# Two silus by tanh, and the copies of the relative products moved from ScalarE to VectorE

**Trace summary.** How to read it: one execution, slowest core, us unless ns; L and a number is a source line. 1 busy time by engine, 2 the same in 40 slices (tenths; PEclk the granted TensorE clock), 3 DMA queues, 4 the chain that set the end, 5 groups by cost and what they waited for, 6 DMA issues and landing times.

```text
span 496.7 us, 16840 instructions
## 1 busy us (share of the span) xinstructions
PE 401.9 (81%) x6431; PEld 316.4 (64%) x6431; DVE 379.9 (76%) x999; ACT 377.8 (76%) x765; POOL 339.3 (68%) x432
## 2 busy tenths in 40 slices
PE   3413777998898996989799987988899999998884
PEld 1102555777677684777567775867767676777663
DVE  6798488797679697887679697976688787979742
ACT  2203897989789996889588987887698989888850
POOL 5464547568495968786766958786587868686454
PEclk9999999999899999999899999999799999999995
DMA  6586654367744453467743453668535353535200
GB/s 174 141 157 143 164 155 130 107 199 168 165 113 129 114 177 113 147 178 164 164 122 95 111 167 107 176 164 180 120 110 144 93 168 104 163 97 143 63 13 16
DMA packets 93197, 66.53 MB, mean 134 GB/s; under 512 B 4988, under 2 KB 92862, under 8 KB 93118
## 3 DMA queue, kind: packets, MB, share of 16 engines
q1 hardware_dynamic: 93118, 65.47, 49.9%
HBM read 42.25 MB, written 23.21 MB: 132 GB/s over the span
## 4 chain that ended last, share of the span: by engine, by line
PE 36%; ACT 21%; DMA 13%; issue 13%; POOL 8%; DVE 6%; SPq 3%; DVEq 0%; POOLq 0%; ACTq 0%
PE p_t L1111 10%; ACT pT L717 8%; PE p_pv L1213 8%; DMA d_skew<-d_rows 7%; ACT lrow L709 7%; PE p_rv L1236 4%; DMA win<-d_skew 4%; PE p_s L1185 4%; PE p_m L1275 2%; PE p_m L1288 2%; PE p_m L1111 2%; POOL d_rows L565 2%; DVE lrow L936 1%; ACT pv_sb L791 1%; PE p_m L1149 1%
## 5 line engine op out<-in xcount | busy, mean ns | idle before, releaser
L936 DVE CUSTOM_DVE_ANT_1 lrow<-p_s,win 128x512 f32<-128x512 f32 x240 | 161.2, 672 | 79.6 <-PE p_s L1185 72.3
L709 ACT ACTIVATE lrow<-lrow,mins 128x512 f32<-128x512 f32 x256 | 188.8, 738 | 2.2 <-DVE mins L936 2.2
L1111 PE MATMUL p_t<-ident,lrow 128*128 128x128 f32 x1024 | 159.5, 278 | 29.7 <-ACT pT L717 26.0
L717 ACT ACTIVATE pT<-p_t 128x512 f32<-128x512 f32 x256 | 156.0, 610 | 1.4 <-PE p_t L1111 1.4
L1111 PEld LDWEIGHTS p_t<-ident,lrow 128*128 128x128 f32 x1024 | 117.8, 142 | 57.8 <-issue 32.1
L1185 PE MATMUL p_s<-k_st,q_st 96*128 96x128 bf16 (+1 forms) x640 | 100.7, 256 | 9.2 <-DMA k_st<-d_parts 4.9
L565 POOL TENSOR_TENSOR d_rows<-d_rows,steps 128x512 f32<-128x512 f32 x64 | 82.1, 1283 | 5.0
L562 POOL TENSOR_TENSOR steps<-band,d_rows 128x512 f32<-128x512 f32 x64 | 69.2, 1081 | 11.5 <-ACT d_rows L725 11.4
L1213 PE MATMUL p_pv<-pT,vv 128*9 128x128 f32 x2048 | 69.8, 278 | 0.7 <-ACT pT L717 0.7
L1185 PEld LDWEIGHTS p_s<-k_st,q_st 96*128 96x128 bf16 x640 | 48.3, 98 | 25.3 <-issue 8.3
L1213 PEld LDWEIGHTS p_pv<-pT,vv 128*9 128x9 f32 x2048 | 50.3, 92 | 12.5 <-issue 10.9
(11 more groups left out here) (150 smaller groups left out, 664.9 us busy)
## 6 DMA issues: line engine op xcount, KB each, us to landing
d_skew<-d_rows SPq DMA_DIRECT2D x64, 256.0 KB, 3.3
win<-d_skew SPq DMA_DIRECT2D x32, 512.0 KB, 4.0
win<-d_skew SPq DMA_DIRECT2D x32, 384.0 KB, 3.5
d_parts<-qk_parts SPq DMA_DIRECT2D x12, 224.0 KB, 3.1
k_st<-d_parts SPq DMA_DIRECT2D x8, 336.0 KB
k_st<-d_parts SPq DMA_DIRECT2D x8, 224.0 KB
d_parts<-qk_parts SPq DMA_DIRECT2D x12, 128.0 KB, 3.9
q_st<-d_parts SPq DMA_DIRECT2D x16, 96.0 KB
```

Of the source, the lines that this page charges most:

```text
L709: act.activation(lrow[:, n % LRING, :], lrow[:, n % LRING, :], ACT.Exp, bias=mins[:, n % 8:n % 8 + 1], scale=-1.0).then_inc(a_p, 1)
L717: act.activation(pT[:, n % PRING, :, :].rearrange("p a b -> p (a b)"), p_t[n % 2][:, :], ACT.Copy)\
L936: dve.tensor_tensor_reduce(halves[0], halves[1], rel, -1.0, BIG, ALU.add, ALU.min, mins[:, n % 8:n % 8 + 1]).then_inc(v_l, 1)
L1111: return pe.transpose(dst, src, ident[0:rows, 0:rows])
```

**Starting point.**

| | us |
|---|---|
| time, median of 3 runs | 498.21 (495.43 to 501.76) |
| the profiled execution's own time | 499.59 |
| its span | 496.7 |
| TensorE busy | 401.9 |
| VectorE busy | 379.9 |
| ScalarE busy | 377.8 |
| GpSimd busy | 339.3 |
| the two additions of one on VectorE (`f_e` and `ffn_e`) | 8.5 and 4.3 |
| GpSimd's product with `f_e` | 15.0 |
| GpSimd's product into `ffn_gate`, one of 16 | 0.46 |
| ScalarE's copy of down into `ffn_f` | 4.4 |

**Reference program.**

```python
def _L0_attn_ref(x, mask, Wq, bq, Wk, bk, Wv, bv, Wo, bo, embK, embV):
    ...
    logits = jnp.einsum('bhqd,bhkd->bhqk', q, k) + jnp.einsum('bhqd,qkd->bhqk', q, rk)
    w = jax.nn.softmax(logits, axis=-1)
    out = jnp.einsum('bhqk,bhkd->bhqd', w, v) + jnp.einsum('bhqk,qkd->bhqd', w, rv)
    out = out.transpose(0, 2, 1, 3).reshape(nb, seq_len, NH * DK)
    return out @ Wo.T + bo

def _L0_ffn_ref(x, w_gate, w_up, w_down):
    ...
    gate = fp4_linear(x, w_gate)
    y = fp4_linear(x, w_up)
    h = jax.nn.silu(gate) * y
    return fp4_linear(h, w_down)
x = L0_attn_x
xn = _layernorm(x, axis=-1)
s = _L0_attn_ref(xn, ...)
g = _silu(_L0_ffn_ref(xn, L0_ffn_w_gate, L0_ffn_w_up, L0_ffn_w_down))
x = x + s * g
return x
```

**Modification.** silu(g) is written as (g/2)(1 + tanh(g/2)). The halves are put into the weights, as they are copied. ScalarE then leaves a tanh, and VectorE multiplies it with the product in PSUM in one instruction. The up job moves from slot 9 to slot 10, and the gate of the output has two buffers. Separately, `copy_rel` of the groups within the loop becomes `copy_later_rel` on VectorE; the first three groups stay on ScalarE.

```diff
--- before.py
+++ after.py
@@ -75,7 +75,7 @@
 
 LAG_EXP, LAG_T, LAG_EV, LAG_PV = 2, 4, 5, 10
 
-UNIT_JOBS = {"xq": 7, "gate": 8, "up": 9, "ht": 22, "down": 33, "pvt": 28, "at": 43, "wo": 47}
+UNIT_JOBS = {"xq": 7, "gate": 8, "up": 10, "ht": 22, "down": 33, "pvt": 28, "at": 43, "wo": 47}
 
 BATCH_JOBS = {"xn": 3, "q": 5, "v": 18, "k": 20}
 
@@ -176,8 +176,7 @@
         t_a, hq = f_g, f_e
         hqT = sb("hqT", [P, 3, P])
         ffn_e = sb("ffn_e", [P, P])
-        ffn_f = sb("ffn_f", [P, P])
-        ffn_gate = sb("ffn_gate", [P, P])
+        ffn_gate = sb("ffn_gate", [P, 2, P])
         pv_q = sb("pv_q", [P, NH, DK])
         rinv = sb("rinv", [P, NH])
         relT = sb("relT", [P, NH, GRP, DK])
@@ -291,10 +290,8 @@
 
         v_q = [sem("quant_x_vector_steps"), sem("quant_h_vector_steps")]
         g_q = [sem("quant_x_pool_steps"), sem("quant_h_pool_steps")]
-        v_f = sem("silu_reciprocals")
-        g_f = sem("silu_times_up")
-        v_o = sem("output_silu_reciprocals")
-        g_o = sem("output_gates")
+        a_tanh = sem("gate_tanh_ready")
+        a_otanh = sem("output_tanh_ready")
         a_pv = sem("pv_copied")
         v_rel = sem("rel_values_transposed")
         g_att = sem("attention_steps")
@@ -591,24 +588,12 @@
                 u = due(n, 6)
                 if u is not None:
                     finish_quant(0, u)
-                u = due(n, 13)
-                if u is not None:
-                    pool.wait_ge(v_f, 4 * u + 4)
-                    pool.wait_ge(m_free, JOB[("up", u)] + 1)
-                    pool.tensor_tensor(f_g[:, :], f_g[:, :], f_e[:, :], ALU.mult).then_inc(g_f, 1)
                 u = due(n, 16)
                 if u is not None:
                     quant_t(1, u, f_g[:, :])
                 u = due(n, 20)
                 if u is not None:
                     finish_quant(1, u)
-                u = due(n, 42)
-                if u is not None:
-
-                    pool.wait_ge(v_o, 2 * u + 2)
-                    if u:
-                        pool.wait_ge(g_end, 2 * u)
-                    pool.tensor_tensor(ffn_gate[:, :], ffn_f[:, :], ffn_e[:, :], ALU.mult).then_inc(g_o, 1)
                 v = due(n, 38)
                 if v is not None:
 
@@ -634,8 +619,8 @@
 
                     y = y_end[:, :]
                     pool.wait_ge(m_free, JOB[("wo", v)] + 1)
-                    pool.wait_ge(g_o, v + 1)
-                    pool.tensor_tensor(y, y, ffn_gate[:, :], ALU.mult).then_inc(g_end, 1)
+                    pool.wait_ge(m_free, JOB[("down", v)] + 1)
+                    pool.tensor_tensor(y, y, ffn_gate[:, v % 2, :], ALU.mult).then_inc(g_end, 1)
                     pool.wait_ge(g_end, 2 * v + 1)
                     pool.wait_ge(s_xe, 16 * (v + 1))
                     pool.tensor_tensor(y, y, x_end[:, :], ALU.add).then_inc(g_end, 1)
@@ -739,10 +724,10 @@
             def copy_weights(k):
                 job_full(act, "wffn", k)
                 if k < 2:
-                    act.activation(gate_up_w[:, k, :], p_m[:, 0:F], ACT.Copy).then_inc(m_free, 1)
+                    act.activation(gate_up_w[:, k, :], p_m[:, 0:F], ACT.Copy, scale=(0.5, 1.0)[k]).then_inc(m_free, 1)
                 else:
-                    act.activation(down_w[:, 0:2, :].rearrange("p a b -> p (a b)"), p_m[:, 0:2 * P], ACT.Copy)
-                    act.activation(down_w[0:96, 2, :], p_m[0:96, 2 * P:3 * P], ACT.Copy).then_inc(m_free, 1)
+                    act.activation(down_w[:, 0:2, :].rearrange("p a b -> p (a b)"), p_m[:, 0:2 * P], ACT.Copy, scale=0.5)
+                    act.activation(down_w[0:96, 2, :], p_m[0:96, 2 * P:3 * P], ACT.Copy, scale=0.5).then_inc(m_free, 1)
 
             for n in range(SLOTS):
 
@@ -758,8 +743,7 @@
                     job_full(act, "gate", u)
                     if u:
                         act.wait_ge(g_q[1], 3 * u)
-                    act.activation(f_e[:, :], p_m[:, 0:F], ACT.Exp, scale=-1.0)
-                    act.activation(f_g[:, :], p_m[:, 0:F], ACT.Copy).then_inc(m_free, 1)
+                    act.activation(f_e[:, :], p_m[:, 0:F], ACT.Tanh).then_inc(a_tanh, 1)
                 u = due(n, UNIT_JOBS["ht"] + 1)
                 if u is not None:
                     job_full(act, "ht", u)
@@ -769,9 +753,8 @@
                 if u is not None:
                     job_full(act, "down", u)
                     if u:
-                        act.wait_ge(g_o, u)
-                    act.activation(ffn_e[:, :], p_m[:, 0:P], ACT.Exp, scale=-1.0)
-                    act.activation(ffn_f[:, :], p_m[:, 0:P], ACT.Copy).then_inc(m_free, 1)
+                        act.wait_ge(m_free, JOB[("down", u - 1)] + 1)
+                    act.activation(ffn_e[:, :], p_m[:, 0:P], ACT.Tanh).then_inc(a_otanh, 1)
                 b = due_batch(n, BATCH_JOBS["xn"] + 1)
                 if b:
                     copy_xnT(b)
@@ -797,8 +780,6 @@
                     probs(n - LAG_EXP)
                 if LAG_EV <= n < HEADS + LAG_EV:
                     copy_probs(n - LAG_EV)
-                if n % GRP == 2 and n // GRP + AHEAD < GROUPS:
-                    copy_rel(n // GRP + AHEAD)
                 if n == 16:
                     act.wait_ge(g_etab, 2)
                     act.wait_ge(v_rt, 1)
@@ -997,9 +978,17 @@
             dve.wait_ge(g_own, 2)
             dve.tensor_reduce(own_row[:, :], own_src[:, :, :], AX.X, ALU.max).then_inc(v_const, 1)
 
+            def copy_later_rel(g):
+
+                dve.wait_ge(t_r, 2 * (g + 1))
+                dve.wait_ge(s_dw[(g - DRING) % BRING], 16 * ((g - DRING) // BRING + 1))
+                dve.tensor_copy(d_rows[:, g % DRING, :, :].rearrange("p a b -> p (a b)"), p_r[:, :]).then_inc(a_r, 1)
+
             for n in range(SLOTS):
                 if n < HEADS:
                     partial_rows(n)
+                if n % GRP == 2 and n // GRP + AHEAD < GROUPS:
+                    copy_later_rel(n // GRP + AHEAD)
 
                 u = due(n, 2)
                 if u is not None:
@@ -1016,10 +1005,13 @@
                 u = due(n, 17)
                 if u is not None:
                     quant_exponent(1, u)
-                u = due(n, 35)
-                if u is not None:
-                    dve.wait_ge(m_free, JOB[("down", u)] + 1)
-                    dve.tensor_scalar(ffn_e[:, :], ffn_e[:, :], 1.0, None, ALU.add).then_inc(v_o, 1)
+                u = due(n, UNIT_JOBS["down"] + 1)
+                if u is not None:
+                    dve.wait_ge(a_otanh, u + 1)
+                    if u >= 2:
+                        dve.wait_ge(g_end, 2 * (u - 2) + 1)
+                    dve.scalar_tensor_tensor(out=ffn_gate[:, u % 2, :], in0=ffn_e[:, :], scalar=1.0, in1=p_m[:, 0:P],
+                                             op0=ALU.add, op1=ALU.mult).then_inc(m_free, 1)
                 v = due(n, UNIT_JOBS["wo"] + 1)
                 if v is not None:
                     job_full(dve, "wo", v)
@@ -1031,29 +1023,17 @@
                 u = due(n, 1)
                 if u is not None:
                     quant_max(0, u, xn[:, u, :])
-                for i in range(3):
-                    u = due(n, 10 + i)
-                    if u is not None:
-
-                        dve.wait_ge(v_f, 4 * u + 1)
-                        third = f_e[:, i * F // 3:(i + 1) * F // 3]
-                        dve.reciprocal(third, third).then_inc(v_f, 1)
-                u = due(n, 10)
+                u = due(n, UNIT_JOBS["up"] + 1)
                 if u is not None:
                     job_full(dve, "up", u)
                     dve.tensor_tensor(f_g[:, :], f_g[:, :], p_m[:, 0:F], ALU.mult).then_inc(m_free, 1)
-                u = due(n, 14)
-                if u is not None:
-                    dve.wait_ge(g_f, u + 1)
+                u = due(n, 12)
+                if u is not None:
+                    dve.wait_ge(m_free, JOB[("up", u)] + 1)
                     quant_max(1, u, f_g[:, :])
                 u = due(n, 19)
                 if u is not None:
                     quant_round(1, u)
-                u = due(n, 39)
-                if u is not None:
-
-                    dve.wait_ge(v_o, 2 * u + 1)
-                    dve.reciprocal(ffn_e[:, :], ffn_e[:, :]).then_inc(v_o, 1)
                 v = due(n, RELV_END)
                 if v is not None:
 
@@ -1072,8 +1052,11 @@
 
                 u = due(n, 9)
                 if u is not None:
-                    dve.wait_ge(m_free, JOB[("gate", u)] + 1)
-                    dve.tensor_scalar(f_e[:, :], f_e[:, :], 1.0, None, ALU.add).then_inc(v_f, 1)
+                    dve.wait_ge(a_tanh, u + 1)
+                    if u:
+                        dve.wait_ge(g_q[1], 3 * u)
+                    dve.scalar_tensor_tensor(out=f_g[:, :], in0=f_e[:, :], scalar=1.0, in1=p_m[:, 0:F],
+                                             op0=ALU.add, op1=ALU.mult).then_inc(m_free, 1)
                 for e, tab in enumerate((rel_vl, rel_vr)):
                     if n == 13 + 2 * e:
```

**Outcome.** Slower: a run takes 4.4% more time than it did.

The changed kernel takes 517.49 us (median of 4 runs, 514.52 to 519.18) against 496.82 us before (median of 4 runs: the three of the table above and one more of 491.76 us). The ratio is 1.0445, with a 95% interval of 1.0337 to 1.0553, so the kernel became 4.5% slower, about 21 us. The profiled execution has a span of 512.8 us, 16.1 us more than before, at a granted TensorE clock of 0.991 (0.974 before), so the clock is not the reason.

A forecast was written before the change was run, and what follows sets the result against it. The prediction took no engine as full, the bound being the chain from TensorE to VectorE, ScalarE and back; reliefs of 12.5 + 2.6 + 1.4, about 16 us, gave 482 us, between 466 and 496.

The forecast's parts named there:

- the new waits should take little: Up follows gate through Tanh and VectorE, which waits for both Tanhs and the skewed rows; its 79.6 us idle gives room.
- The gain that was summed, 12.5 + 2.6 + 1.4 us: On the path: 12% of 104 us on ScalarE, 7% of 40 on GpSimd, 5% of 30 on VectorE; about 16 us.
- the rows named in the forecast: ScalarE loses 61 copies of the relative products, 37.5 us, and PSUM copies of gate and down, 7.7 and 4.4 us.
- the rows of the forecast: VectorE loses reciprocals and two additions, about 70 us; gains 61 copies, about 41, and two fused multiplications, about 12: net 17.
- an engine's share of the chain times its relief: Relief of an engine is worth about its part of the chain that ended last: ScalarE 21%, GpSimd 8%, VectorE 6%.
- a price of 41 us within its slack: VectorE gains the 61 copies, about 41 us at 672 ns each; idle 79.6 us before its score pass, it has room.
- The way to the other side that was named: On ScalarE, Tanh and Exp share no table: 64 loads of 1.283 us, 82 us, time near 555 us; slower had chance 0.07.

**Why the prediction was wrong.**

The forecast was 482 us, faster, and the kernel became slower, 517.49 against 496.82 us.

**The main cause is the place of the up job, a new wait for TensorE.** The fused product of gate and Tanh is done by VectorE at the end of slot 9, so the change moves up from slot 9 to 10 on TensorE and its read by VectorE from slot 10 to 11. Two things follow. The read stands behind the score pass of head 11, and the very next job on the same PSUM bank, the transpose of the attention output in slot 11, has to wait for it: 12.3 us of TensorE, and 44.5 us of ScalarE before its copy of that transpose, 12.7 before. And slot 10 on TensorE now holds pv, relative values and up, which holds back the scores of head 11. Moving up in this way in the kernel before, with no other part of the change, cost 26 us (525.9 against 499.42). With up left in slot 10 but read ahead of that score pass, the changed kernel took 510.1 us against 499.42, about half of the loss. With up back in slot 9, for which VectorE multiplies gate and Tanh ahead of the score pass of head 9, and all else kept, it took 502.33 against 500.53.

**The step of the prediction that failed** is the sentence that the new waits should take little, since VectorE stands idle 79.6 us before its score pass and has room. It named the new dependence, up behind gate through Tanh and VectorE, but asked only whether VectorE has time for it. For VectorE that came true: ahead of the two fused products, the product with up and the copies it stands idle for 1.4 us in all. But 72.3 of the 79.6 us of idle time were VectorE waiting for the scores from TensorE. What had to be asked is who waits for VectorE's read: TensorE, which has 256 heads in one queue and the next job of `p_m` one slot later.

**The gain that was summed, 12.5 + 2.6 + 1.4 us, did not come.** The engines did get lighter. GpSimd lost 23.3 us of busy time (22 forecast). ScalarE lost 33.7 us, or 9% where 12% had been taken: the rows named in the forecast fell by the 49.6 us, but its instructions overlap, as these two, which start 0.61 us apart where the first lasts 0.72:

```profile
211.49 0.72 ACT L694 ACTIVATE lrow<-lrow,mins 128x512 f32<-128x512 f32 x1
212.10 0.59 ACT L702 ACTIVATE pT<-p_t 128x512 f32<-128x512 f32 x1
```

The Trainium skill, "ScalarE: Activation LUTs", section "What ACT_TABLE_LOAD costs", gives 93 ns of overlap between instructions of ScalarE back to back; the trace has 0.11 us in this pair. VectorE lost 9.8 us instead of 17: the rows of the forecast fell by 16.2 us, but others got longer, as two steps of the quantising on `t_b` and `xqT`, from 30.1 to 34.2 us. What failed is the conversion, an engine's share of the chain times its relief. With up back in slot 9 ScalarE still works 34 us less and GpSimd 23.5 us less than in the kernel before, and the time is 1.8 us above it (ratio 1.0001 to 1.0199), not 16 below. With the copies moved alone, ScalarE worked 24.3 us less (353.5 against 377.8) and the kernel was slower too. The relief became waiting. GpSimd's wait for the reciprocal of the scales of h rose from 49.8 to 109.5 us, and was still 83.6 with up back: the silu ends sooner, but VectorE makes that reciprocal in slot 15 in any case. Each engine's steps stand in fixed slots here, and a step that ends sooner waits for the next one's slot.

**The copies on VectorE** were forecast as a price of 41 us within its slack. The price was right (41.6 us, 682 ns each), the slack was not where they stand: moved alone they made the kernel 1.05% slower (1.0042 to 1.0168), as each stands between two score passes and TensorE and ScalarE wait for the next row minimum (4.2 to 12.8 us and 2.2 to 10.6 us).

**The way to the other side that was named did not happen.** Tanh and Exp share a table: the trace after has one load ahead of the first Exp, 1283 ns, and none at a Tanh. The Trainium skill, "ScalarE: Activation LUTs", section "Table sets: the hidden batching unit", lists tanh in the set of exp, and the trace agrees. The time near 555 us that the prediction gave for this way does not follow from its terms: 82 us of loads on top of 482 would be 564. The kernel became slower by a way that had been set aside as small.

What stays open: in the four experiments that start from the changed kernel and so keep the tanh, heads 12 to 15 of a unit take 0.30 to 0.55 us more than the 6.14 before, with the copies on either engine; in the changed kernel itself it is 0.08. No run took that apart. Whether the silus by tanh alone, with up in slot 9 and the copies on ScalarE, would gain anything was not tried.

**What to carry to other kernels.**

When a change moves a producer by a slot, look at the next user of the buffer it frees, and at what the consumer does ahead of its read; one PSUM bank that several jobs share makes a queue over engines. Idle time of an engine says when it may work longer, not when it may read later: ask who waits for it. Lighter engines gained nothing here while their neighbours' slots stayed fixed, so try moving what follows together with what got faster, and time the new order alone.

**What the runs showed of the hardware.**

A copy of a whole PSUM bank to SBUF (128x512, float32) takes 682 ns on VectorE and 615 ns on ScalarE (597 ns in the three that stayed there), so the copies cost the same busy time on either engine within about 14%; VectorE had been expected to need about its 672 ns of the score pass, and did. A product of a PSUM tile with an SBUF tile of 352 columns took 516 ns on VectorE in the changed kernel, with an addition fused into it or without, each right behind a score pass: the addition cost nothing. The plain product took 461 ns before, with the same tiles and shape. The difference goes with what ran ahead of it: in the three kernels with reciprocals, where it stands right behind one, it takes 460 or 461 ns (16 times in each), even a slot later; in the five without, where it stands behind a score pass or a copy or starts after an idle stretch, 509 to 521 ns. Why a reciprocal ahead makes it shorter, no run tells.
